# GpSimd's order in the attention stage: indirect transfers one at a time behind five signals a turn, combining behind the power

## What was changed

Scatters take a single k now, so that each of the two transfers of a tile can stand alone. From turn 2 on the 16 gathers of batches 4 to 7 and the 24 scatters of tiles 0 to 11 are one list, `move(0)` to `move(39)`; each turn issues five of it, each behind a signal of its own (first row maximum, fourth score group, fifth row maximum, eighth exponential, second values), fewer in turns 8 to 10. The combine stands behind the power `orr` and the second of them. At the head of the second mixture the scatters of tiles 12 and 13 wait for other signals.

```diff
--- before.py
+++ after.py
@@ -371,7 +371,7 @@
             return pool.iota(rows_of[half][:, :, :, DIM], pattern=[[TOPK, HALF], [1, TOPK]], base=YBASE + TOPK * HALF * half,
                              channel_multiplier=TOPK * TT, allow_small_or_imprecise_dtypes=True)
 
-        def scatter(pool, S, t):
+        def scatter(pool, S, t, k):
 
             pool.wait_ge(S["pos"], 2 * (t // 2) + 2)
             pool.wait_ge(S["xn"], t + 1)
@@ -379,19 +379,24 @@
                 pool.wait_ge(sems["f1"]["xnst"], EMPTIED)
             if t == HALF:
                 pool.wait_ge(S["base"], 6)
-            for k in range(TOPK):
-                if k and t < 12:
-                    pool.wait_ge(sems["f1"]["xnst"], EMPTIED + 16 * (t // 2 + 1))
-                c = k * TT + t
-                pool.indirect_dma_start(out=xr_dram, out_offset=bass.IndirectOffsetOnAxis(ap=slot2[:, c:c + 1], axis=0),
-                                        in_=rows_of[t // HALF][:, t % HALF, k, :], in_offset=None).then_inc(S["sc"], 16)
+            if k and t < 12:
+                pool.wait_ge(sems["f1"]["xnst"], EMPTIED + 16 * (t // 2 + 1))
+            c = k * TT + t
+            pool.indirect_dma_start(out=xr_dram, out_offset=bass.IndirectOffsetOnAxis(ap=slot2[:, c:c + 1], axis=0),
+                                    in_=rows_of[t // HALF][:, t % HALF, k, :], in_offset=None).then_inc(S["sc"], 16)
 
         def moe_gpsimd(pool, S, first):
             if not first:
-                scatter(pool, S, 12)
+                pool.wait_ge(A["x2"], BATCH)
+                scatter(pool, S, 12, 0)
+                scatter(pool, S, 12, 1)
+                pool.wait_ge(S["xnTc"], BATCH)
+                scatter(pool, S, 13, 0)
                 pool.wait_ge(S["lgp"], BATCH)
-                for t in (13, 14, 15):
-                    scatter(pool, S, t)
+                scatter(pool, S, 13, 1)
+                for t in (14, 15):
+                    scatter(pool, S, t, 0)
+                    scatter(pool, S, t, 1)
                 tiles = [range(min(2, SLOT_TILES - 2 * p)) for p in range(PAIRS)]
 
                 pool.wait_ge(S["base"], 3)
@@ -1176,20 +1181,25 @@
             return [not isinstance(t, int) or 0 <= t - k < BATCH for k in range(4)]
 
         def att_gpsimd(pool, S):
+            def row(b, k, u):
+
+                if b >= 3:
+                    pool.wait_ge(S[f"yld{b % 2}"], landed(b) - ROWS)
+                if b >= YRING:
+                    pool.wait_ge(S["comb"], b - YRING + 1)
+                t = 2 * b + u
+                c = k * TT + t
+                pool.indirect_dma_start(out=yk4[:, t % (2 * YRING), k, :], out_offset=None, in_=y_dram[0:SLOT_TILES * P, :],
+                                        in_offset=bass.IndirectOffsetOnAxis(ap=posi[:, c:c + 1], axis=0)
+                                        ).then_inc(first_row(t, k)[0] if b == 0 else S[f"yld{b % 2}"], 16)
+
             def rows(b, ks):
 
-                if ks[0] == 0 and b >= 3:
-                    pool.wait_ge(S[f"yld{b % 2}"], landed(b) - ROWS)
-                if ks[0] == 0 and b >= YRING:
-                    pool.wait_ge(S["comb"], b - YRING + 1)
                 if ks[0] == 1:
                     pool.wait_ge(S[f"yld{b % 2}"], landed(b) - ROWS // 2)
                 for k in ks:
-                    for t in (2 * b, 2 * b + 1):
-                        c = k * TT + t
-                        pool.indirect_dma_start(out=yk4[:, t % (2 * YRING), k, :], out_offset=None, in_=y_dram[0:SLOT_TILES * P, :],
-                                                in_offset=bass.IndirectOffsetOnAxis(ap=posi[:, c:c + 1], axis=0)
-                                                ).then_inc(first_row(t, k)[0] if b == 0 else S[f"yld{b % 2}"], 16)
+                    for u in range(2):
+                        row(b, k, u)
 
             def combine(b):
 
@@ -1224,8 +1234,17 @@
             pool.wait_ge(S["yst0"], 8 * PAIRS)
             pool.wait_ge(S["yst1"], 8 * PAIRS)
             rows(0, (0, 1))
+            def move(n):
+
+                late = n - 4 * (BATCH - YRING)
+                if late < 0:
+                    row(YRING + n // 4, n // 2 % 2, n % 2)
+                else:
+                    scatter(pool, F, late // 2, late % 2)
+
             for t in range(BATCH + 3):
                 A_, B_, C_, D_ = stages_of(t)
+                b, c, d, n = t - 1, t - 2, t - 3, 5 * (t - 2)
                 if A_:
 
                     pool.wait_ge(A["var"], t + 1)
@@ -1237,35 +1256,43 @@
                     rows(2, (0,))
                 if t == 1:
                     rows(2, (1,))
+                    pool.wait_ge(A["xn"], t + 1)
+                    combine(t + 1)
+                    rows(3, (0,))
+                    rows(3, (1,))
                 if 4 <= t <= BATCH + 1:
                     batch_norm(t - 4)
-                if 2 <= t < 4:
-                    rows(t + 2, (0,))
-                for r in SCATTERED[0].get(t, ()):
-                    scatter(pool, F, r)
-                if A_ and t not in (0, BATCH - 1):
-                    pool.wait_ge(A["xn"], t + 1)
-                    combine(t + 1)
+                if B_ and C_:
+                    pool.wait_ge(A["smax"], b * 6 + 1)
+                    move(n)
+                if t == BATCH + 1:
+                    pool.wait_ge(A["st"], c * 8 + 1)
+                    move(34)
+                    move(35)
                 if D_ and t != BATCH + 2:
-                    pool.wait_ge(A["msq"], t - 2)
+                    pool.wait_ge(A["msq"], d + 1)
                     pool.tensor_tensor(orr[:], oms[:], neg_half[:, 0:2 * HEADS], ALU.pow).then_inc(A["rms"], 1)
-                if t == 1:
-                    rows(3, (0,))
-                if 4 <= t < BATCH - 2:
-                    rows(t + 2, (0,))
-                for n, r in enumerate(SCATTERED[1].get(t, ())):
-                    if n and B_:
-                        pool.wait_ge(A["smax"], (t - 1) * 6 + 5)
-                    elif n:
-                        pool.wait_ge(A["prob"], (t - 2) * 8 + 7)
-                    scatter(pool, F, r)
-                if 1 <= t < BATCH - 2:
-                    if t >= 4:
-                        pool.wait_ge(A["smax"], (t - 1) * 6 + 5)
-                    rows(t + 2, (1,))
-
-        SCATTERED = ({7: (2,), 8: (5,), 9: (8,), 10: (11,)}, {6: (0, 1), 7: (3, 4), 8: (6, 7), 9: (9, 10)})
-
+                if B_ and C_:
+                    pool.wait_ge(A["s"], b * 6 + 4)
+                    move(n + 1)
+                    if A_ and t != BATCH - 1:
+                        combine(t + 1)
+                    if t < BATCH:
+                        pool.wait_ge(A["smax"], b * 6 + 5)
+                        move(n + 2)
+                    pool.wait_ge(A["prob"], c * 8 + 8)
+                    move(n + (3 if t < BATCH else 2))
+                    pool.wait_ge(A["o"], c * 2 + 2)
+                    move(n + (4 if t < BATCH else 3))
+                if t == BATCH + 1:
+                    pool.wait_ge(A["x2"], d + 1)
+                    move(36)
+                    pool.wait_ge(A["o"], c * 2 + 2)
+                    move(37)
+                if t == BATCH + 2:
+                    pool.wait_ge(A["ow"], d + 1)
+                    move(38)
+                    move(39)
         def att_scalar(act):
             act.activation(spad, eps_c[:], ACT.Exp)
             act.wait_ge(A["wT"], 1)
```

## The program it belongs to

```python
# ffn (twice): router, top 2 of 8 experts, LayerNorm inside each expert
probs, idx = jax.lax.top_k(softmax(xt @ Wr + br), 2)
h = _layernorm(relu(einsum('td,edf->etf', xt, W1) + b1), g1, be1)
y = _layernorm(relu(einsum('etf,efd->etd', h, W2) + b2), g2, be2)
out = einsum('te,etd->td', gate, y)
# attention: 16 score maps of 256 x 256 a batch, causal softmax, pairs subtracted
w = attn[:, :, 0] - lam * attn[:, :, 1]
o = einsum('bhqk,bhkd->bhqd', w, v)
o = o * rsqrt(mean(o * o, axis=-1) + EPS) * (1.0 - LAMBDA_INIT)
# whole
x = x + 0.5 * ffn(layernorm(x)); x = x + attn(layernorm(x)); x = x + 0.5 * ffn(layernorm(x))
```

## Baseline

| | before |
|---|---|
| median of 3 runs | 482.33 us (481.25 to 485.54) |
| the profiled execution | 484.53 us, span 482.8 us |
| granted TensorE clock, mean | 0.985 |
| PE busy | 430.0 us (89%) |
| DVE busy | 353.2 us (73%) |
| ACT busy | 293.5 us (61%) |
| POOL (GpSimd) busy | 243.4 us (50%) |
| indirect gathers `yk` (POOL, 32) | 31.8 us, mean 993 ns |
| indirect scatters `xr_scratch` (POOL, 32) | 31.6 us, mean 987 ns |
| row maxima `mx` (DVE, 48) | 58.4 us, mean 1220 ns |
| powers `orr` (POOL, 7) | 20.5 us, mean 2927 ns |

### One profiled run, no edit

One profiled execution on the slowest core, in us unless ns is written; L12 is line 12 of the kernel. 1 busy time (PEld: TensorE's weight loads), 2 busy tenths in 40 slices (PEclk: granted clock), 3 DMA queues, 4 the chain that ended last, 5 costly groups with the idle time before them and its releaser, 6 DMA issues.

```text
span 482.8 us, 12116 instructions
## 1 busy us (share of the span) xinstructions
PE 430.0 (89%) x3762; PEld 289.0 (60%) x3763; DVE 353.2 (73%) x1276; ACT 293.5 (61%) x593; POOL 243.4 (50%) x344
## 2 busy tenths in 40 slices
PE   7999999999989977889989989878769999999994
PEld 7653676777765444556566555555326777777743
DVE  5884777777876277778889898763653887878764
ACT  1495776666654154787877777737214667666540
POOL 8684634333401457474765956657341454555440
PEclk9997999999999999899999999999989999999999
DMA  7901144445431110100000001001012111111017
GB/s 233 345 21 29 33 137 143 142 162 199 138 121 66 34 34 22 24 13 12 24 24 24 18 19 40 29 23 46 26 44 50 44 55 53 52 55 51 33 40 251
DMA packets 25854, 35.09 MB, mean 73 GB/s; under 512 B 4281, under 2 KB 18545, under 8 KB 24658
## 3 DMA queue, kind: packets, MB, share of 16 engines
q1 hardware_dynamic: 20866, 24.62, 15.7%
q0 software_dynamic: 4944, 9.90, 7.2%
HBM read 15.45 MB, written 18.24 MB: 70 GB/s over the span
## 4 chain that ended last, share of the span: by engine, by line
DVE 31%; PE 25%; ACT 13%; issue 13%; DMA 6%; POOL 6%; DVEq 4%; SPq 0%; POOLq 0%; ACTq 0%
ACT wide L643 8%; DVE st L1043 6%; DVE mx L1646 5%; DVE yy L1060 3%; DMA yk<-y_scratch,posi 3%; DVE st L1066 3%; ACT early L1291 3%; DVE yy L1064 2%; PE bank L1914 2%; POOL yk L1190 2%; DVEq L1060 2%; POOL xr_scratch L386 2%; DVE mv L1071 2%; DMA early<-y_scratch 2%; PE bank L1809 2%
## 5 line engine op out<-in xcount | busy, mean ns | idle before, releaser
L809 PEld LDWEIGHTS bank<-w2c,hT 128*128 128x128 f32 x624 | 74.3, 191 | 24.8 <-issue 24.3
L809 PE MATMUL bank<-w2c,hT 128*128 x624 | 76.7, 276 | 3.8 <-DVE yy L1060 2.0
L791 PE MATMUL bank<-w1s,xT 128*128 x156 | 73.7, 593 | 0.6 <-DVE w2c L1800 0.6
L1291 ACT ACTIVATE early<-bank 128x768 f32<-128x768 f32 x64 | 51.9, 814 | 24.3 <-PE bank L1464 23.6
L1646 DVE TENSOR_REDUCE mx<-bank 128x4 f32<-128x1024 f32 (+1 forms) x48 | 58.4, 1220 | 9.2 <-PE bank L1444 9.0
L414 POOL DMA_INDIRECT y_scratch<-yo,dest_u x39 | 39.2, 1004 | 50.0 <-ACT yo L658 43.7
L424 POOL DMA_INDIRECT xgw<-xn_scratch,slot_u x39 | 37.1, 951 | 54.0 <-PE bank L783 44.2
L1043 DVE BATCH_NORM_STATS2 st<-wide 128x6 f32<-128x512 f32 x78 | 50.2, 685 | 18.2 <-ACT wide L643 16.8
L665 ACT COPY hT<-bank 128x1024 f32<-128x1024 f32 (+1 forms) x40 | 39.6, 990 | 24.2 <-PE bank L800 24.2
L800 PE MATMUL bank<-ident,wide 128*128 128x128 f32 x312 | 42.0, 277 | 6.5 <-ACT wide L643 6.2
L1190 POOL DMA_INDIRECT yk<-y_scratch,posi x32 | 31.8, 993 | 23.0 <-DMA yk<-y_scratch,posi 6.6
(11 more groups left out here) (341 smaller groups left out, 915.7 us busy)
## 6 DMA issues: line engine op xcount, KB each, us to landing
xr_scratch<-row_buf SPq DMA_DIRECT2D x8, 1032.0 KB
xgw<-xr_scratch SPq DMA_DIRECT2D x39, 64.5 KB
y_scratch<-yo SPq DMA_DIRECT2D x19, 128.0 KB, 1.8
w1s<-in_L_ffn_W_dram SPq DMA_DIRECT2D x1, 2048.0 KB, 9.9
early<-y_scratch SPq DMA_DIRECT2D x8, 256.0 KB, 3.6
xn_scratch<-row_buf SPq DMA_DIRECT2D x1, 1024.0 KB
out_dram<-xs SPq DMA_DIRECT2D x8, 128.0 KB, 2.2
row_buf<-row_buf SPq DMA_DIRECT2D x6, 128.0 KB
```

Of the source, the lines that this page charges most:

```text
L791: last = pe.matmul(bank[1 + 2 * u + j][:], xT[:, u, j, :], w1s[:, bass.ds(e * FF, FF)], start=True, stop=True)
L809: last = pe.matmul(bank[7][:, j * DIM:(j + 1) * DIM], hT[:, u, j, c * P:(c + 1) * P], w2c[:, bass.ds(e * (FC * DIM) + c * DIM, DIM)], star ...
L1291: act.activation(prob[:, g], quad[:, low:low + 2, 0:3 * P], ACT.Exp).then_inc(A["prob"], 1)
```

## On the chip

Change in run time: +2.4%.

| | before | after |
|---|---|---|
| median of 10 runs | 484.97 us (481.25 to 486.93) | 496.55 us (492.58 to 498.50) |
| the profiled execution | 484.53 us, span 482.8 us | 494.31 us, span 492.6 us |
| granted TensorE clock, mean | 0.985 | 0.976 |
| PE busy | 430.0 us | 434.1 us |
| DVE busy | 353.2 us | 357.9 us |

The changed kernel takes 1.0241 times the time of before (95% interval 1.0202 to 1.0280): 11.6 us more by the medians, 9.8 us more by the two profiled spans. All ratios here are formed over the fast runs, so they can differ a little from the quotient of two medians.

What follows compares the result with a forecast made beforehand. Attention turns of about 20 us were taken as paced by VectorE's row maxima, with TensorE waiting and ScalarE's exponentials alternating. The terms -3.0 + 2.5 - 0.8 = -1.3 us gave 481.0 us, 478.0 to 483.8 us in 8 cases of 10.

Steps and rivals of the forecast that it cites:

- freeing `od` and `oms` from the combine gives 3.0 us: Turns 3 to 6, VectorE ahead of a row maximum: 0.5 us on `od` in two turns, on `oms` in four; 3.0 us saved.
- the moved combine costs 0.5 us in each of five turns, 2.5 us: Behind the power and one more gather, the combine lands beside VectorE's subtraction and copies cutting q and k; 2.5 us lost.
- the last scatters win 0.8 us: End of attention: one of the last six scatters goes ahead of the last logits, the slots then bound it; 0.8 us saved.
- the other moves of transfers count nothing: Indirect transfers spread from four to five a turn in turns 2 to 6, down from six in 7 and 8; nothing counted.
- The way to the other side: Subtraction and copies held 1.0 us each in five turns, against 3.8 us saved; two scatters beside last turn's chain; near 484.5 us.

## Afterwards

### Why the prediction was wrong

The prediction was 481.0 us (478.0 to 483.8), a change of -1.3 us in three terms from the 482.33 us of three runs; over ten runs the kernel before took 484.97 us and the changed one 496.55 us, 11.6 us more.

The main cause: the second transfer of a turn was put ahead of the combine, and so the combine's first multiplication started almost together with VectorE's subtraction that cuts q and k into pieces, which took 1.63 to 1.85 us instead of 0.68 us in turns 2 to 6. With that transfer and the combine swapped, and nothing else, the kernel took 487.38 us instead of 496.55; there the subtraction took 0.68 us, and only the small routing operation `oh` was still held (0.86 us instead of 0.18). Some 4 to 5 us of the loss is TensorE's clock, which fell from 1.00 (2.4 GHz) to 0.50 (1.2 GHz) behind the idle time that this made; with that time filled by matmuls that do no work the kernel took 492.15 us, and turns 4 to 6 together 63.22 us instead of 67.96.

- **That freeing `od` and `oms` from the combine gives 3.0 us** (two VectorE operations of stage D, the pair difference and the mean squares) was right for the two operations and too much for the time. In turns 3 to 6 they took 3.1 us less together (in turn 5 `oms` 0.17 us instead of 0.76 and `od` 0.42 instead of 0.93), but from the first row maximum to the third these turns won only 0.47, 0.05, 0.42 and 0.34 us, 1.3 us together. The rest went into other waits: in turn 5 VectorE now waits 0.85 us ahead of `oms` for ScalarE's squares instead of 0.48, and the third row maximum follows the second after 2.22 us instead of 1.91. Turn 2 was 1.05 us shorter there as well, but it has neither operation: there the profile before had a granted clock of 0.54 from 192.0 to 195.7 us, and the profile after 1.00.
- **That the moved combine costs 0.5 us in each of five turns, 2.5 us,** is the step that failed first. From the third row maximum to the sixth, turns 2 to 6 grew by 1.17, 1.25, 1.67, 1.79 and 1.75 us, 7.6 us. The subtraction was named, with about the right upper bound for one overlap (1.04 us; it grew by 0.95 to 1.17 us), but the sum took 0.5 us of it. What was left out is that hold-ups come in a row: in turn 5 the subtraction waited 1.0 us for the multiplication, and the routing operation `oh`, which the prediction did not name, another 0.67 us for the addition. Nor was it asked when the combine would start: the 1.0 us transfer ahead of it moved the start onto the start of the subtraction. With the combine alone moved behind the power in the kernel before, the time was 1.0030 times that of before (0.9994 to 1.0065), since its multiplication then ended where the subtraction starts. The move behind the power, which the prediction priced, was not the costly part; the order of transfer and combine was.
- **TensorE's clock was not in the sum at all.** It is nearly half of the loss. From the sixth row maximum to the first of the next turn, turns 4 to 6 grew by 1.07, 2.41 and 1.17 us, 4.6 us in the profile, at a granted clock down to 0.50. Over the ten timed runs the kernel's mean granted clock lay between 0.959 and 0.982, and the fastest of them (492.58 us) had the highest.
- **That the last scatters win 0.8 us** was right in its mechanism: 0.61 us, with the slots of the last batch as the new bound. It was lost again in turn 9 (+0.86 us), where two scatters that stand ahead of the power begin late; without the wait for the second values ahead of a turn's fifth transfer, 0.62 us of that came back.
- **That the other moves of transfers count nothing** held only with the right order around them. With the combine alone put back the first transfer of a turn stood ahead of the power, the power came late, and the kernel took 487.99 us, 1.0097 times the time of before; with that transfer behind the power as well it took 484.65 us, against 484.19 us of the kernel before beside it.
- **The way to the other side** that the prediction named (1.0 us each on the subtraction and on the copies in five turns, near 484.5 us) had the subtraction right (0.95 to 1.17 us each). The copies were not held: in turn 5 they took 0.62 and 0.55 us, against 0.62 and 0.74 us before; `oh` was, and with `oh` and the clock left out this way could not reach what was measured.

The hold-up itself is shown by the ends of the two operations in turn 5: GpSimd's multiplication ended at 260.97, the subtraction at 261.52, 1.70 us after its start; in the kernel with the swap the same operation took 0.68 us. The Trainium skill, "SBUF — State Buffer", section "SBUF: two separate sides", states that a VectorE operation contends with GpSimd for one pair of ports when it has two SBUF inputs and the GpSimd operation reads SBUF, or when it runs in a mode that uses two ports, that the one that starts first keeps it for its whole length, and that the other stands still. The traces agree on what is held up: the operations with two SBUF inputs (the subtraction, `od`, `oh`) and a one-input one between SBUF tensors (`oms`), while the row maxima, which read PSUM, took 1.20 to 1.23 us in every trace, seven of them beside an operation of the combine after the change. On who goes first they agree only in part. In the kernel before `od` started at 249.58, behind the multiplication at 249.19, and was held. But after the change, in turns 2 to 6, the subtraction's recorded start is 0.04 to 0.26 us ahead of the multiplication's (259.82 and 259.93 in turn 5), and still the multiplication kept its 1.04 us. GpSimd's one-element operation began within 0.11 us of the subtraction each time; whether it took the ports first no row shows.

### What to carry to other kernels

When GpSimd work is moved, write down the moment at which each of its SBUF operations will start and what VectorE starts at that moment: a transfer of 1 us ahead of a tensor operation was worth 9 us here, by the start that it moved. Price hold-ups as a chain, not one by one, and follow them to TensorE: where its idle time grows by a microsecond or two, add a term for the clock, read from a stretch at the lower level. Parts of a change that are cheap one by one can be dear together: the combine moved alone cost 0.3%, the rest of the change without it 1.0%, and both 2.4%.

### What the runs showed of the hardware that was not expected

In turns 4 to 6 after the change, idle times of TensorE of 2.10, 2.17 and 2.14 us were each followed by a granted clock of 0.50 (1.2 GHz), for 3.4, 6.8 and 3.4 us. With 1.67 us of matmuls put into the gap of turn 5, and as many into the others, the clock stayed at 1.00 and turn 5 took 21.10 us instead of 23.59. The Trainium skill, "TensorE: Matmul & The Clock Gate", section "Part 1: The HAM clock gate", states that the halved clock is the resting state and that activity releases it. The trace agrees: in turn 5 TensorE was busy for 2.94 of 3.00 us and for 3.67 of 3.70 us of the two stretches before the clock was 1.00 again.

At shorter gaps the clock fell in some executions and not in others. With the combine ahead of the second transfer the gap was 1.15 us in each of turns 4 to 6, and the clock fell in turns 4 and 6 but not in turn 5. With the combine alone moved in the kernel before it was 1.15 or 1.16 us in the same turns, and the clock stayed at 1.00 in all three. In turn 8 all eight profiled kernels have a gap of 0.80 or 0.81 us at the same place, and in three of them the clock fell for 3.4 us within 0.7 us of its end. So single profiles of two kernels can differ by a fall that the change has nothing to do with, worth 1.6 us there; the medians of many runs and the mean clock of each guard against it.

The hold-up goes both ways: the one-element operation on GpSimd that stands between those of the combine took 0.18 us alone, 0.52 us behind the start of the subtraction after the change, and 0.65 us (starting at 256.67) in the kernel with the combine moved alone.
